# Reordering the front of a one-core attention and expert layer, and spreading its weight splitting over more units

## What was changed

Five things are done at once. On VectorE and ScalarE the norm of the second batch stands behind the splitting of M and of the bias vector. On TensorE, M's first four high products are issued before the low part of W is waited for, and the transposes of the first batch stand behind M's third product of four, not its second. The last transpose of the second batch, with its high and low parts, stands ahead of the small products of the first batch. The retention weights are split one piece in every odd unit from 1 to 39, where two pieces stood in each slot from -2 to 7; their loads and the first table's load are later. The hardware loop over pairs of chunks 1 to 6 is written out, on every engine that has it.

```diff
--- before.py
+++ after.py
@@ -346,10 +346,7 @@
 
         for j in range(-LEAD, PAIR):
             slot(0, j)
-        with engine.Fori(1, PAIRS // 2 - 1) as i:
-            for j in range(PAIR):
-                slot(i, j)
-        for i in range(PAIRS // 2 - 1, PAIRS):
+        for i in range(1, PAIRS):
             for j in range(PAIR):
                 slot(i, j)
         slot(PAIRS - 1, PAIR)
@@ -364,6 +361,10 @@
 
         ahead = place // LT + 1
         return ahead % 2, place % LT, (2 * i + ahead) * KD + place % LT, 2 * i + ahead
+
+    def weight_piece(n):
+
+        return divmod(n // 2, KD) if n % 2 and 0 < n < 2 * N_W * KD else None
 
     def early(n, step):
 
@@ -513,10 +514,10 @@
                     t_load((n + LEAD) // LT + 2, (n + LEAD) % LT)
                 if n >= 0 and n // LT + 2 < BATCH * CHUNKS:
                     n_load(n // LT + 2, n % LT)
-                if n in (-1, 1, 3):
-                    weight((n + 5) // 2)
-                if 24 <= n < 28:
-                    tables(0, (n - 24,))
+                if n in (10, 18, 26):
+                    weight(n // 8 + 1)
+                if 48 <= n < 52:
+                    tables(0, (n - 48,))
                 early(n, step)
                 if n >= 100 and n % 5 == 0 and (n - 100) // 5 < LT:
                     out_bias((n - 100) // 5)
@@ -692,13 +693,13 @@
                 norm_high(act, s, LN_BANKS, sem, i, i)
             for k in range(KD):
                 t_high(0, k, k, 0)
-            norm_root(act, s, sem, batch_tiles(1), 1)
             for k in range(KD):
                 act.wait_ge(sem["m_psum"], k + 1)
                 act.activation(w_hi[:, 3, k, :], bank[2 + k][:, :], ACT.Copy, scale=1 / W_SCALE)\
                    .then_inc(sem["m_hi"], 1)
             act.wait_ge(sem["u_cols"], 1)
             act.activation(u_hi[:, :], u_cols[:, :], ACT.Copy).then_inc(sem["u_hi"], 1)
+            norm_root(act, s, sem, batch_tiles(1), 1)
             query_high(0)
             for i in (LT + 2, LT + 3):
                 norm_high(act, s, LN_BANKS, sem, i, i)
@@ -747,9 +748,9 @@
                     norm_root(act, s, moe, batch_tiles(0), 0)
 
             def slot(i, j):
-                if isinstance(i, int) and i == 0 and j >= -2:
-                    w_high((j + 2) // 2, j % 2 * 2)
-                    w_high((j + 2) // 2, j % 2 * 2 + 1)
+                piece = weight_piece(PAIR * i + j)
+                if piece is not None:
+                    w_high(*piece)
                 if within(i, j + LEAD + LT):
                     t_high(*split_piece(i, j + LEAD))
                 if within(i, j) and within(i, j + LT):
@@ -864,10 +865,6 @@
                 norm_low(dve, s, LN_BANKS, sem, i, i)
             for k in range(KD):
                 t_low(0, k, k, 0)
-            dve.wait_ge(sem[f"x_in{LT}"], 16)
-            for i in batch_tiles(1):
-                norm_stats(dve, s, sem, i)
-            norm_scale(dve, s, sem, batch_tiles(1), LT, 1)
             for k in range(KD):
                 dve.wait_ge(sem["m_hi"], k + 1)
                 dve.scalar_tensor_tensor(out=w_lo[:, 3, k, :], in0=bank[2 + k][:, :],
@@ -881,6 +878,10 @@
             dve.tensor_copy(norm_b[:, 0:1], SMALL[:, 32:33]).then_inc(sem["norm_b"], 1)
             dve.wait_ge(sem["u_hi"], 1)
             dve.tensor_tensor(u_lo[:, :], u_cols[:, :], u_hi[:, :], ALU.subtract).then_inc(sem["u_lo"], 1)
+            dve.wait_ge(sem[f"x_in{LT}"], 16)
+            for i in batch_tiles(1):
+                norm_stats(dve, s, sem, i)
+            norm_scale(dve, s, sem, batch_tiles(1), LT, 1)
 
             def query_low(b):
                 for d in range(KD):
@@ -892,6 +893,7 @@
                        .then_inc(sem["qt_lo"], 1)
                 if b == 0:
                     norm_low(dve, s, LN_BANKS, sem, LT + 2, LT + 2)
+                    norm_low(dve, s, LN_BANKS, sem, LT + 3, LT + 3)
                 dve.wait_ge(sem["exb_psum"], b + 1)
                 dve.wait_ge(sem["norm_b"], 1)
                 dve.tensor_scalar(ex_b[:, b * LT:(b + 1) * LT], SMALL[:, b * LT:(b + 1) * LT],
@@ -899,7 +901,6 @@
             for i in batch_tiles(1):
                 norm_apply(dve, s, sem, i, 1)
             query_low(0)
-            norm_low(dve, s, LN_BANKS, sem, LT + 3, LT + 3)
             for k in range(KD):
                 n_low(0, k, k, 0)
             query_low(1)
@@ -1214,9 +1215,9 @@
                     dve.scalar_tensor_tensor(out=weighed[:, m, CHUNK:2 * CHUNK], in0=prob[:, m, :],
                                              scalar=P_SCALE, in1=weighed[:, m, 0:CHUNK],
                                              op0=ALU.mult, op1=ALU.subtract).then_inc(sem["p_lo"], 1)
-                if isinstance(i, int) and i == 0 and j >= -2:
-                    w_low((j + 2) // 2, j % 2 * 2)
-                    w_low((j + 2) // 2, j % 2 * 2 + 1)
+                piece = weight_piece(PAIR * i + j)
+                if piece is not None:
+                    w_low(*piece)
                 if within(i, j + LEAD + LT):
                     t_low(*split_piece(i, j + LEAD))
                 if within(i, j) and within(i, j + LT):
@@ -1316,8 +1317,18 @@
 
         @block.tensor
         def _(pe):
-            for e in range(KD):
-                if e == 2:
+            pe.wait_ge(sem["wx_hi"], 1)
+            for d in range(KD):
+                pe.matmul(bank[2 + d][:, :], w_hi[:, 4, 0, d * P:(d + 1) * P], w_hi[:, 4, 0, :],
+                          start=True, stop=False)
+            pe.wait_ge(sem["wx_lo"], 1)
+            for d in range(KD):
+                pe.matmul(bank[2 + d][:, :], w_hi[:, 4, 0, d * P:(d + 1) * P], w_lo[:, 4, 0, :],
+                          start=False, stop=False)
+                pe.matmul(bank[2 + d][:, :], w_lo[:, 4, 0, d * P:(d + 1) * P], w_hi[:, 4, 0, :],
+                          start=False, stop=False)
+            for e in range(1, KD):
+                if e == KD - 1:
                     pe.wait_ge(sem["ident_in"], 16)
                     for i in batch_tiles(0):
                         norm_turn(pe, s, LN_BANKS, sem, i, i)
@@ -1325,7 +1336,7 @@
                 for d in range(KD):
                     last = three(pe, bank[2 + d][:, :], w_hi[:, 4, e, d * P:(d + 1) * P],
                                  w_lo[:, 4, e, d * P:(d + 1) * P], w_hi[:, 4, e, :],
-                                 w_lo[:, 4, e, :], e == 0, e == KD - 1)
+                                 w_lo[:, 4, e, :], False, e == KD - 1)
                     if e == KD - 1:
                         last.then_inc(sem["m_psum"], 1)
             pe.wait_ge(sem["ones"], 1)
@@ -1353,6 +1364,8 @@
                     last.then_inc(sem["q_psum"], 1)
                     if b == 0 and d:
                         norm_turn(pe, s, LN_BANKS, sem, LT + d - 1, LT + d - 1)
+                    if b == 0 and d == KD - 1:
+                        norm_turn(pe, s, LN_BANKS, sem, LT + 3, LT + 3)
                 pe.wait_ge(sem["u_lo"], 1)
                 pe.wait_ge(sem["u"], 1)
                 pe.wait_ge(sem["norm_b"], 1)
@@ -1364,8 +1377,6 @@
                                      xt_lo[:, e, cols], u_hi[:, e:e + 1], u_lo[:, e:e + 1],
                                      e == 0, e == KD - 1)
                 last.then_inc(sem["exb_psum"], 1)
-                if b == 0:
-                    norm_turn(pe, s, LN_BANKS, sem, LT + 3, LT + 3)
             pe.wait_ge(sem["qt_lo"], KD)
 
             def project(i, h):
```

## The program it belongs to

```python
x = x + xattn(layernorm(x), ctx, W, b)       # x: 2 x 512 x 512, ctx: 2 x 8192 x 512
x = x + retention(layernorm(x), Wq, Wk, Wv, Wg, Wo, ...)
x = x + moe(layernorm(x), gate_w, fc1, fc2, ...)   # 8 experts, 2 of them per token

def xattn(ix, iother, W, b):
    ex = einsum('bld,ed->ble', ix, W) + b
    eother = einsum('bld,ed->ble', iother, W) + b
    scores = einsum('bld,bmd->blm', ex, eother)
    return einsum('blm,bmd->bld', softmax(scores), iother)
```

## Baseline

| what | value |
|---|---|
| time, median of 3 | 1292.73 us (1291.48 to 1293.8) |
| the profiled execution's own time | 1292.18 us |
| its span | 1290.4 us |
| mean granted TensorE clock | 0.983 of full speed |
| TensorE busy | 1231.5 us (95%) |
| VectorE busy | 953.4 us (74%) |
| ScalarE busy | 678.6 us (53%) |

### One profiled run, no edit

One profiled execution on the slowest core, in us unless ns is written; L12 is line 12 of the kernel. 1 busy time (PEld: TensorE's weight loads), 2 busy tenths in 40 slices (PEclk: granted clock), 3 DMA queues, 4 the chain that ended last, 5 costly groups with the idle time before them and its releaser, 6 DMA issues. The chain is left out here.

```text
span 1290.4 us, 21682 instructions
## 1 busy us (share of the span) xinstructions
PE 1231.5 (95%) x7526; PEld 653.0 (51%) x7526; DVE 953.4 (74%) x2026; ACT 678.6 (53%) x1421; POOL 227.8 (18%) x352
## 2 busy tenths in 40 slices
PE   7889999999999999999999999997499999999998
PEld 3434444444444444444444444443377666666664
DVE  6588777777778878787977588997786666666667
ACT  4655544544444545344445463433476666666661
POOL 2221122112211212121222100110640000000032
PEclk9999999999999999999999999998699999999999
DMA  7186878766666746474646342200676566656653
GB/s 263 58 210 158 220 201 208 196 156 148 153 147 141 155 113 173 106 180 95 160 121 157 98 90 66 66 1 1 228 277 242 195 246 249 232 193 246 243 202 120
DMA packets 183658, 210.17 MB, mean 163 GB/s; under 512 B 144632, under 2 KB 145144, under 8 KB 174625
## 3 DMA queue, kind: packets, MB, share of 16 engines
q1 hardware_dynamic: 157264, 121.33, 34.1%
q0 software_dynamic: 26320, 87.91, 22.4%
HBM read 162.72 MB, written 14.16 MB: 137 GB/s over the span
## 5 line engine op out<-in xcount | busy, mean ns | idle before, releaser
L72 PE MATMUL bank<-arena_sb 128*128 128x512 f16 (+2 forms) x1840 | 635.2, 346 | 14.3 <-DVE arena_sb L836 7.9
L73 PE MATMUL bank<-arena_sb 128*128 128x512 f16 (+2 forms) x1840 | 634.9, 346 | 0.0
L74 PE MATMUL bank<-arena_sb 128*128 128x512 f16 (+2 forms) x1840 | 634.7, 346 | 0.0
L72 PEld LDWEIGHTS bank<-arena_sb 128*128 128x128 f16 x1840 | 180.2, 98 | 177.1 <-DVE arena_sb L836 9.1
L74 PEld LDWEIGHTS bank<-arena_sb 128*128 128x128 f16 x1840 | 180.2, 98 | 157.2 <-issue 0.8
L73 PEld LDWEIGHTS bank<-arena_sb 128*128 128x128 f16 x1840 | 180.3, 98 | 154.9 <-issue 0.8
L763 ACT ACTIVATE arena_sb<-arena_sb 128x1 f32<-128x1 f32 x128 | 26.0, 203 | 361.0 <-DVE arena_sb L1237 361.0
L1974 DVE SCALAR_TENSOR_TENSOR arena_sb<-arena_sb 128x512 f16<-128x512 f32 x256 | 158.0, 685 | 16.8 <-ACT arena_sb L1833 10.1
L454 POOL DMA_DIRECT2D arena_sb<-ctx_t x128 | 68.9, 539 | 553.4 <-DVE arena_sb L836 537.4
L1202 DVE SCALAR_TENSOR_TENSOR XN_sb<-XN_sb,arena_sb,bank 128x512 f32<-128x512 f32 x128 | 95.3, 745 | 72.2 <-PE bank L74 71.5
L1229 DVE TENSOR_REDUCE arena_sb<-bank 128x1 f32<-128x512 f32 x128 | 87.7, 685 | 39.1 <-PE bank L74 39.0
(11 more groups left out here) (235 smaller groups left out, 1239.7 us busy)
## 6 DMA issues: line engine op xcount, KB each, us to landing
arena_sb<-fc SPq DMA_DIRECT2D x64, 1024.0 KB, 5.1
arena_sb<-ctx_t POOLq DMA_DIRECT2D x128, 256.0 KB, 4.0
arena_sb<-ctx_n POOLq DMA_DIRECT2D x128, 256.0 KB, 4.2
arena_sb<-w POOLq DMA_DIRECT2D x5, 1024.0 KB, 8.2
disp<-arena_sb SPq DMA_DIRECT2D x16, 256.0 KB, 4.7
arena_sb<-disp SPq DMA_DIRECT2D x7, 512.0 KB, 5.7
expert_out<-arena_sb SPq DMA_DIRECT2D x7, 512.0 KB, 3.3
arena_sb<-arena_sb SPq DMA_TRANSPOSE x128, 3.1
```

The lines of the kernel that those rows point to most:

```text
L72: pe.matmul(out, left_hi, right_hi, start=first, stop=False)
L73: pe.matmul(out, left_hi, right_lo, start=False, stop=False)
L74: return pe.matmul(out, left_lo, right_hi, start=False, stop=last)
```

## Expected

TensorE was taken to bound the attention part wherever it is fed, so gains lay in the first 120 us: 4.5 + 5.6 + 1.5 - 0.5 = 11.1 us, giving 1281.6 us, range 1275 to 1287.

## Measured

The edit hardly moved the run time (-0.3%).

The changed kernel takes 1287.59 us (median of 12 runs, 1284.09 to 1293.1), the kernel before 1291.69 us (12 runs, 1289.52 to 1293.8). The ratio is 0.997, interval 0.9959 to 0.9981: faster by about 4 us, where 11 were forecast. The profiled execution took 1286.98 us, its span is 1285.2 us.

The account below looks back on a forecast made before the run.

Parts of the forecast that it names:

- odd units that overrun: Units 9 to 39, slower case: units with a weight piece overrun without recovery, 16 x 0.6 us; slower by over 0.2%: 0.03.
- code that comes late: Written-out loop, slower case: the unrolled streams are fed late, some 5 us; with the overruns 1296 us.
- The front: Work before unit 0: norm behind M, norm beside the query products, last transpose moved ahead; together 4.5 us.
- M's low part: Second batch on VectorE: with the norm behind M, its low part should start about 3 us earlier, not the full 3.7.
- these later transposes: First batch's transposes on TensorE: standing later, they help M's product end sooner; no size of their own.
- The wait that the earlier last transpose should have hidden: TensorE before unit 0: the last transpose, now ahead of the small products, hides a wait of 1.4 us.
- The warm-up: Two warm-up units lose two weight pieces each: 2.4 us at most, 1.5 us counted.
- units 0 to 7: VectorE's turn falls from 5.87 us to a mean of 4.97, so TensorE's 5.16 sets the pace: 5.6 us.
- the deduction for the odd ones: Units 9 to 39, a piece every second time: 0.1 us over, made up by the next unit; 0.5 us taken off.

## Looking back

### Why the prediction of 1281.6 us was wrong

**The main cause.** The change put the kernel 10.8 us ahead by unit 12, against 11.1 forecast, and then half of that was lost in the profiled execution, and more in the median, from 170 us on, for a reason that the sum didn't hold. Splitting the weights later also moved three loads of 1 MB each, from 67, 79 and 91 us to 116, 157 and 204 us. There the softmax weights' DMA transposes are on the path that feeds TensorE. Behind the load at 157 us the next two transposes took 12.6 and 14.7 us from issue to landing instead of 3.1. TensorE stood idle for 3.3 us in two waits for just these two, and the granted clock then went down to 0.83 for the next 10 us (part of it at 1.2 GHz), which held 39 products instead of 48, another 9 x 0.215 = 1.9 us. The lead over the kernel before fell from 10.8 us to 5.6 us there, and was 5.3 us at the last unit. With the same bytes loaded as four quarters over eight units the kernel took 1278.57 us against 1291.92 for the kernel before, with no such wait; with the loads left out it took 1279.36 us; with three redundant loads put into the kernel before, that one went from 1291.0 to 1296.52 us.

**Why a late transpose costs at all.** A unit's softmax weights sit in one of two buffers; a DMA transposes them into tiles that TensorE reads three units after the scores, and ScalarE may write the buffer again two units later, 2 x 5.16 = 10.3 us, once the transpose has landed. Counted from a transpose's issue less is left of that. For the one issued at 159.97 us, ScalarE was ready for the buffer after 8.5 us and TensorE for the tiles after 11.4 us (172.66 - 1.33 - 159.97). A landing after 3.1 us hides in both, one after 12.6 us in neither, and the two engines started again together, at 172.70 and 172.66 us. It went the same way with the next transpose, and the two are those of units 21 and 22, where the lead fell. Behind the loads at 116 and 204 us the transposes took 9.8 and 9.0, 11.3 and 7.0 us: ScalarE waited, TensorE didn't. In the kernel before, the same loads went out around the first units, when VectorE turned over in 5.87 us; the transposes behind them took 4.5, 6.8 and 6.9 us, and nothing waited for them.

**The step that failed** is the one that treated the splitting as work of VectorE and ScalarE alone and put every effect of the change into the first 120 us. The loads that feed the pieces moved with them, and the prediction gave them no term. Among its ways to a slower time stood odd units that overrun and code that comes late. Neither occurred: between units 12 and 20 the lead is constant to 0.5 us though every other unit has a piece, and the loop written out alone gave a ratio of 1.0006 (0.9994 to 1.0018).

**The terms that were summed.** The front was put at 4.5 us. The first score's maximum came 2.8 us earlier in the two traces (55.41 to 52.63 us), but that moment differs between traces of the same front: 54.71 to 56.71 us in three with the old one, 51.22 to 52.63 us in seven with the new one, 3.6 us between the means. The front alone measured 1287.6 us against 1291.0, ratio 0.9969 (0.9956 to 0.9982), an interval of 2.3 to 5.7 us. So the front is worth rather 3.6 us than 4.5.

M's low part started 1.9 us earlier and not 3. The norm, 3.7 us, was gone from in front of it, but the split of the first batch's transposes ended 1.8 us later (19.3 instead of 17.5 us), as the transposes now stand behind M's third product; the prediction had named these later transposes as a help. Nor could a low part that is ready 3 us earlier give 3 us by itself, as TensorE had waited 1.7 us for it: it reached the query products 0.8 us earlier and waited 1.1 us less. The wait that the earlier last transpose should have hidden stayed at 1.3 us of 1.4: on VectorE its low part still stands behind that of the last query product and of the tile before, and starts at 37.5 us.

The warm-up was put at 1.5 us and gave 3.6: from the first maximum to the first accumulation the time fell from 17.6 to 14.0 us, three slots at 1.2 us, as VectorE's chain set their pace in full. The prediction counted two of these slots as warm-up and the third among units 0 to 7. These units, with the deduction for the odd ones, were put at 5.1 us. The lead grew by 6.2 us from unit 0 to 7 and fell by 1.8 us to unit 12, as the kernel before, with no pieces left, did five units in 23.9 us where the changed one took 25.7; that leaves 4.4 us. VectorE's turns came out as forecast, 5.27 us with a piece and 4.66 without. In this pair of traces the sum is 2.8 + 3.6 + 4.4 = 10.8 us against the 11.1 forecast: the terms' errors cancel, which is luck.

**What the loads do to the transposes.** It isn't the meeting with the zero writes: with these moved to units 53 to 68 the kernel took 1286.13 us and the waits were still there, 5.8 us in three. Nor is it the size of the packets, as the profile counts them: four loads of 256 KB in 2 KB packets, issued within one unit, gave 1288.77 us and a median transpose of 10.4 us, and 8 KB packets spread over the units gave 1278.31 us and 3.5 us. The Trainium skill states in "DMA: Bandwidth & Descriptors", section "Queues, rings and completion order", that each DMA engine takes turns between the queues that have work, a packet at a time. That a transpose lasts longer while 1 MB waits in another queue agrees with it (12.6 against 3.1 us). A dependence on packet size, which one might read into it, isn't borne out by the two runs. What passes inside the DMA engines stays open, and so does why the delay outlasts the load's own 9.8 us and why the same loads delayed the transposes of the kernel before by less: behind the burst the queues hold the context loads as well (11.3 us instead of 4.1), and no run took these away.

**What stays open.** The changed kernel's runs reach from 1284.09 to 1293.1 us, and those with the spread quarters from 1277.66 to 1279.7. That the size of the loss differs from run to run fits the waits, but isn't shown: each trace is of one execution. Without the loss the change gave more than the forecast time of 1281.6 us: the three kernels without the burst took 1278.31 to 1279.36 us. Of the 13.7 us between the spans of the kernel before and the one with spread quarters, 11.4 are there at unit 127; the other 2.3 us lie behind it and weren't followed up.

### What to carry to other kernels

When work is moved in time, move the transfers that feed it in the sum as well, and ask what they pass on the way: here three loads of 1 MB, each issued in one unit, cost more than half of what the change had gained. A load whose deadline is far off goes out in parts (here one every second unit), each after the last has landed; the parts' shape mattered little. A transfer on the path has to land before the first engine that needs it is ready: here ScalarE was 8.5 us after the issue, of a buffer's turn of 10.3 us, and TensorE 11.4 us. Such a transfer is checked by its latency in the trace, beside every large load, not by the mean bandwidth: the kernel that spread the load moved 221 GB/s from 100 to 200 us with no wait, the one with the burst 207 GB/s and lost 3.3 us of TensorE.

### What the runs showed of the hardware

A 1 MB load on GpSimd's queue, or four of 256 KB within 2.1 us, brought the first of SyncE's DMA transposes behind it from 3.1 us to between 9.2 and 14.3 us (twelve such places in four kernels), and the effect outlasted the load: the one issued at 157.38 us landed after 9.8 us, but TensorE's two waits began 13.9 and 20.6 us behind its issue. At the start of the kernel before the same loads brought the transposes to 4.5, 6.8 and 6.9 us only, and with the new front alone to 4.7, 9.2 and 6.0 us. With 256 KB every second unit the median transpose was 3.3 and 3.5 us from 155 to 172 us, and the longest from 105 to 235 us 5.4 and 6.9 us, though the DMA engines were busy for 0.91 of the time from 100 to 200 us.

Idle TensorE was followed by a lower clock in some places and not in others. After the waits of 1.3 and 2.0 us in the changed kernel the granted clock was 0.83 over the next 10 us, which cost 1.9 us more. In the kernel with four quarters in one unit it was 0.66 over the 5 us from 131 us on, after a wait of 2.2 us. In the one with the zero writes moved away it stayed at 1.00 after a wait of 3.2 us.
